# Causal attention inside a fused two-layer transformer kernel: who sends the row maxima, in which order the matmuls are issued, and how masks and V copies are cut

### Which function is being tuned?

```python
# layer 0, x is (1, 1024, 512)
q = _apply_rope(q, cos, sin)
k = _apply_rope(k, cos, sin)
scores = jnp.einsum('bhqd,bhkd->bhqk', q, k) / jnp.sqrt(jnp.asarray(hd, x.dtype))
causal = jnp.tril(jnp.ones((T, T), bool))
scores = jnp.where(causal, scores, jnp.asarray(-jnp.inf, x.dtype))
attn = jax.nn.softmax(scores, axis=-1)
y = jnp.einsum('bhqk,bhkd->bhqd', attn, v)
...
# layer 1
k_h = jnp.repeat(k, GROUP_SIZE, axis=1)
v_h = jnp.repeat(v, GROUP_SIZE, axis=1)
scores = jnp.einsum('bhqd,bhkd->bhqk', q, k_h) / math.sqrt(HEAD_DIM)
causal = jnp.triu(jnp.ones((t, t), dtype=bool), k=1)
scores = jnp.where(causal[None, None], jnp.finfo(scores.dtype).min, scores)
attn = jax.nn.softmax(scores, axis=-1)
ctx = jnp.einsum('bhqk,bhkd->bhqd', attn, v_h)
```

### Which lines change?

Five things change in attention, in both layers. The DMA of a unit's maxima is issued by ScalarE, after its fifth exponential of the unit before, in place of SyncE, where it stood between the loads of queries and keys. The two value visits of a pair of key tiles follow each other with nothing between. One mask matmul covers a bank of one or two heads (384 for both layers in place of 512, over the same columns). How far the maxima run ahead is counted in matmul columns, and is 2500 columns more than two units; GpSimd's cutting of the maxima is placed by the same count between its triangle selects. GpSimd copies V once for both halves of a head group, not once for each. Besides, only the first two query loads and the first key load are issued ahead of attention; the others, and the load of x of layer 0, are issued at its start.

```diff
--- before.py
+++ after.py
@@ -17,6 +17,7 @@
 
 
 from contextlib import ExitStack
+from itertools import accumulate
 
 import numpy as np
 
@@ -196,7 +197,8 @@
         wo = [view(arena_f, 8192 * n, [KC, C]) for n in range(2)]
         adapter(nc, d, ad, x_loaded, x_tok, v_tok, w0_hl, x0_hl, arena_o, ident, gating, psum, stacked,
                 wo[0], wo_hl[0])
-        attention(nc, 0, att, stacked, arena_o, arena_p, arena_x, v_tok, v_grp, ident_b, maskb, psum)
+        attention(nc, 0, att, stacked, arena_o, arena_p, arena_x, v_tok, v_grp, ident_b, maskb, psum,
+                  (x_tok[:, :, :], d["x"].rearrange("(t p) c -> p t c", p=P), x_loaded))
         w1_raw = view(v_tok[:, :, :].rearrange("p t c -> p (t c)"), 0, [KC, C + 2 * P])
         finish_attention(nc, 0, d, x_loaded, x_tok, xT, ad["y"], arena_o, arena_s, w1_raw, wo[1],
                          wo_hl[0], yT_hl, ident, eps, psum, None, None)
@@ -583,8 +585,6 @@
 
             sp.wait_ge(turn_ready, turns.index(("V", NT - 1)) + 1)
             stacked.load_first(sp)
-            sp.dma_start(x_tok[:, :, :], d["x"].rearrange("(t p) c -> p t c", p=P))\
-                .then_inc(x_loaded, 16)
 
         @block.gpsimd
         def _(pool):
@@ -717,14 +717,13 @@
 
     def load_first(self, sp):
 
-        for u in range(NS):
-            self.load_q(sp, u)
-            if u % CH == 0:
-                self.load_k(sp, u // CH)
+        self.load_q(sp, 0)
+        self.load_k(sp, 0)
+        self.load_q(sp, 1)
 
 
 def attention(nc, layer, phase, stacked, arena_o, arena_p, arena_x, v_tok, v_grp, ident_b, maskb,
-              psum):
+              psum, x_load=None):
 
 
 
@@ -767,6 +766,17 @@
 
     lists = [entries(b) for b in range(NU + 1)]
     first_entry = [sum(len(x) for x in lists[:b]) for b in range(NU + 2)]
+
+    columns = [[0 if what == "T" else what[3] * len(what[1]) for what in x] for x in lists]
+    columns[NU][0] = 2500
+    reached = list(accumulate(n for x in columns for n in x))
+    unit_columns = [sum(x) for x in columns[0:NU]]
+    LEAD = unit_columns[0] + unit_columns[1] + 2500
+
+    def issued_by(u, slot):
+
+        done = sum(unit_columns[0:u]) + unit_columns[u] * slot // (4 * n_tiles[steps[u][0]])
+        return sum(1 for n in reached if n <= done + LEAD)
 
     def turn_entry(u):
         return first_entry[u + 1] + lists[u + 1].index("T")
@@ -793,26 +803,21 @@
 
         @block.sync
         def _(sp):
-            def load_max(u):
-                s = u % NS
-                sp.wait_ge(qk_taken, turn_entry(u) + 1)
-                sp.dma_start(q_st[KS:KM, s, :].rearrange("j (a q) -> j a q", q=P), mT[:, u % 2, :])\
-                    .then_inc(max_loaded[s], 16)
-
             if layer == 1:
                 stacked.wait_stored(sp)
-            for g in range(CH, NS):
+            stacked.load_q(sp, 2)
+            stacked.load_k(sp, 1)
+            stacked.load_q(sp, 3)
+            for g in range(2, NS):
                 stacked.load_k(sp, g)
-            load_max(0)
+            if x_load:
+                sp.dma_start(x_load[0], x_load[1]).then_inc(x_load[2], 16)
             for u in range(NU):
-                if u + 1 < NU:
-                    load_max(u + 1)
                 if u + NS < NU:
                     sp.wait_ge(scores_ready, first_exp[u + 1])
                     stacked.load_q(sp, u + NS)
                 g, c = divmod(u, CH)
                 if c == 1 and g + NS < NG:
-                    sp.wait_ge(scores_ready, first_exp[u + 1])
                     stacked.load_k(sp, g + NS)
 
         @block.tensor
@@ -836,14 +841,16 @@
                     if c == 0:
                         pe.wait_ge(k_loaded[g % NS], 48 * (g // NS + 1))
                 for n, r in enumerate(heads):
-                    end = width * (n + 1)
                     at = T * key_head(r) + 512 * kc
-                    last = pe.matmul(psum[:, bank, width * n:end],
+                    last = pe.matmul(psum[:, bank, width * n:width * n + width],
                                      q_st[0:KS, b % NS, 512 * r + P * i:512 * r + P * i + P],
-                                     k_st[0:KS, g % NS, at:at + width], start=True, stop=kc < c)
-                    if kc == c:
-                        last = pe.matmul(psum[:, bank, end - P:end], ident_b[:, :], maskb[:, :],
-                                         start=False, stop=True)
+                                     k_st[0:KS, g % NS, at:at + width], start=n == 0, stop=kc < c)
+                if kc == c:
+                    n = len(heads)
+                    last = pe.matmul(psum[:, bank, 0:width * n].rearrange("p (h k) -> p h k", h=n)
+                                     [:, :, width - P:width], ident_b[:, :],
+                                     maskb[:, :].rearrange("p (o k) -> p o k", o=1).broadcast_to([P, n, P]),
+                                     start=False, stop=True)
                 last.then_inc(qk_ready, 1)
 
             def scores(u, kt, p):
@@ -874,47 +881,43 @@
                 else:
                     pe.wait_ge(exp_ready, n + 2)
                 if kt == 0:
-                    pe.wait_ge(vg_ready, u + 1)
+                    pe.wait_ge(vg_ready, u // CH + 1)
                     if u:
                         pe.wait_ge(o_copied, u)
                 for r in range(R):
                     last = pe.matmul(psum[32 * r:32 * r + VW, 6, o:512],
-                                     v_grp[:, u % 2, kt, r if layer == 0 else 0, :],
+                                     v_grp[:, u // CH % 2, kt, r if layer == 0 else 0, :],
                                      pr[(n + r // 2) % NP_RING][:, r % 2, o:512],
                                      start=kt == 0, stop=kt == 4 * c + 3, tile_position=(0, 32 * r))
                 last.then_inc(pv_done, 2)
 
-            for b in range(2):
-                for n, what in enumerate(lists[b]):
-                    entry(first_entry[b] + n, b, what)
+            issued = 0
+
+            def maxima(u, slot):
+                nonlocal issued
+                while issued < issued_by(u, slot):
+                    b = next(x for x in range(NU + 1) if issued < first_entry[x + 1])
+                    entry(issued, b, lists[b][issued - first_entry[b]])
+                    issued += 1
+
+            maxima(0, 0)
             for u, kt in blocks[0:2]:
                 for p in range(2):
                     scores(u, kt, p)
             for u, (c, _) in enumerate(steps):
-                todo = lists[u + 2] if u + 2 <= NU else []
-                n_slots = 4 * n_tiles[c]
-                issued = 0
-
-                def maxima(slot):
-                    nonlocal issued
-                    while issued < (len(todo) if u + 2 == NU else len(todo) * slot // n_slots):
-                        entry(first_entry[u + 2] + issued, u + 2, todo[issued])
-                        issued += 1
-
                 at = blocks.index((u, 0))
                 for n in range(0, n_tiles[c], 2):
                     ahead = blocks[at + n + 2:at + n + 4]
                     for k, (au, akt) in enumerate(ahead):
                         for p in range(2 - k):
                             scores(au, akt, p)
-                            maxima(4 * n + 2 * k + p + 1)
+                            maxima(u, 4 * n + 2 * (2 * k + p) + 1)
                     values(u, n)
-                    maxima(4 * n + 5)
                     values(u, n + 1)
-                    maxima(4 * n + 7)
+                    maxima(u, 4 * n + 6)
                     if ahead:
                         scores(*ahead[1], 1)
-                    maxima(4 * n + 8)
+                    maxima(u, 4 * n + 8)
 
         @block.scalar
         def _(act):
@@ -934,11 +937,19 @@
                 act.wait_ge(pv_done, first_exp[u + 1])
                 act.copy(o_raw[:, g, 512 * c:512 * c + 512], psum[:, 6, :]).then_inc(o_copied, 1)
 
+            def load_max(u):
+                act.wait_ge(qk_taken, turn_entry(u) + 1)
+                act.dma_start(q_st[KS:KM, u % NS, :].rearrange("j (a q) -> j a q", q=P), mT[:, u % 2, :])\
+                    .then_inc(max_loaded[u % NS], 16)
+
+            load_max(0)
             for u in range(NU):
                 for b in range(2 * n_tiles[steps[u][0]]):
                     exp(u, b)
                     if u and b == 3:
                         copy_o(u - 1)
+                    if u + 1 < NU and b == 4:
+                        load_max(u + 1)
             copy_o(NU - 1)
 
         @block.vector
@@ -976,14 +987,12 @@
 
         @block.gpsimd
         def _(pool):
-            def load_v(u):
-
-                n = n_tiles[steps[u][0]]
-                g = steps[u][1]
-                if u >= 2:
-                    pool.wait_ge(pv_done, first_exp[u - 1])
-                pool.tensor_copy(v_grp[:, u % 2, 0:n, 0:kr, 0:D],
-                                 v_tok[:, 0:n, vw * g:vw * g + vw]
+            def load_v(g):
+
+                if g >= 2:
```

(21 more changed lines are left out.)

### Where does the old version spend its time?

The page is one execution under the profiler, slowest core; times in us unless marked ns, Lnnn a source line. Parts: engine busy times, 40 slices in busy tenths (PEclk is TensorE's granted clock), DMA queues, the critical chain, the costliest instruction groups (busy, mean ns, idle before and its releaser), DMA issues. The chain is left out here.

```text
span 1217.8 us, 14933 instructions
## 1 busy us (share of the span) xinstructions
PE 993.2 (82%) x5462; PEld 511.4 (42%) x5462; DVE 684.9 (56%) x1177; ACT 482.3 (40%) x750; POOL 283.4 (23%) x545
## 2 busy tenths in 40 slices
PE   7889564976887897888869488888888887979998
PEld 5557511322322232265536322233223322857766
DVE  6875071645654665367557476556656661845554
ACT  4322202533544454622352115435454455246740
POOL 2552041122211212202235311122122212201400
PEclk9989855888988888898789659889898888989999
DMA  8220430111101010020012401010000000032101
GB/s 292 82 92 24 95 111 33 24 31 53 31 24 53 14 28 2 1 87 1 1 38 66 129 14 25 24 34 21 21 28 27 15 1 1 36 130 71 49 19 52
DMA packets 42235, 57.13 MB, mean 47 GB/s; under 512 B 7280, under 2 KB 30384, under 8 KB 41392
## 3 DMA queue, kind: packets, MB, share of 16 engines
q1 hardware_dynamic: 42160, 56.14, 15.5%
HBM read 43.41 MB, written 12.32 MB: 46 GB/s over the span
## 5 line engine op out<-in xcount | busy, mean ns | idle before, releaser
L974 DVE TENSOR_REDUCE mx<-psum 128x1 f32<-128x512 f32 (+3 forms) x640 | 379.7, 634 | 286.4 <-PE psum L845 222.2
L863 PE MATMUL psum<-arena_s 99*128 99x512 bf16 (+3 forms) x768 | 210.6, 362 | 96.7 <-DMA arena_s<-mT 54.1
L927 ACT ACTIVATE arena_p<-psum 128x1024 f32<-128x1024 f32 x192 | 175.1, 954 | 238.0 <-PE psum L863 237.7
L841 PE MATMUL psum<-arena_s 96*128 96x512 bf16 (+3 forms) x768 | 253.0, 372 | 17.2 <-DMA arena_s<-k_parts 12.4
L927 ACT ACTIVATE arena_x<-psum 128x512 f32<-128x512 f32 (+1 forms) x192 | 120.8, 676 | 177.1 <-PE psum L863 177.0
L841 PEld LDWEIGHTS psum<-arena_s 96*128 96x128 bf16 x768 | 77.1, 105 | 173.6 <-DVE mx L974 88.3
L863 PEld LDWEIGHTS psum<-arena_s 99*128 99x128 bf16 x768 | 57.1, 103 | 198.1 <-ACT arena_p L927 67.0
L881 PE MATMUL psum<-arena_p,v_grp 128*32 128x512 f32 (+1 forms) x768 | 111.9, 666 | 27.3 <-POOL arena_p L1021 27.3
L845 PE MATMUL psum<-maskb,ident_b 128*128 128x128 bf16 x512 | 118.1, 249 | 0.0
L257 PE MATMUL psum<-x_h,w 128*128 128x512 f32 x224 | 88.8, 460 | 10.9 <-DVE w L474 7.8
L1021 POOL TENSOR_SCALAR_AFFINE_SELECT arena_p<-arena_p 128x256 f32<-128x256 f32 x128 | 49.7, 406 | 168.1 <-ACT arena_p L927 168.1
(11 more groups left out here) (202 smaller groups left out, 1239.0 us busy)
## 6 DMA issues: line engine op xcount, KB each, us to landing
q_parts<-arena_p SPq DMA_DIRECT2D x48, 128.0 KB
arena_s<-q_parts SPq DMA_DIRECT2D x32, 192.0 KB, 3.0
ff_raw<-in_w_in SPq DMA_DIRECT2D x11, 512.0 KB, 3.5
arena_s<-q_parts SPq DMA_DIRECT2D x32, 128.0 KB, 3.0
k_parts<-arena_p SPq DMA_DIRECT2D x30, 128.0 KB
arena_w<-in_w SPq DMA_DIRECT2D x12, 256.0 KB, 6.3
arena_s<-k_parts SPq DMA_DIRECT2D x8, 384.0 KB
ff_wd_raw<-in_w_down SPq DMA_DIRECT2D x1, 2560.0 KB, 11.9
```

Of the source, the lines that this page charges most:

```text
L841: last = pe.matmul(psum[:, bank, width * n:end], q_st[0:KS, b % NS, 512 * r + P * i:512 * r + P * i + P], k_st[0:KS, g % NS, at:at + width ...
L863: last = pe.matmul(psum[:, 2 * (n % 2) + t, o:512], k_st[0:KM, g % NS, at:at + P], q_st[0:KM, u % NS, 512 * r + o:512 * r + 512], start=Tr ...
L927: act.activation(pr[n % NP_RING][:, :, o:512], psum[:, 2 * (n % 2):2 * (n % 2) + 2, o:512], ACT.Exp, scale=scale).then_inc(exp_ready, 1)
L974: dve.tensor_reduce(mx[:, b % 2, kc, col:col + 4 * len(heads) - 3:4], src, AX, ALU.max)\
```

### How long did it take before?

| | |
|---|---|
| time, median of 3 runs | 1223.14 us (1223.1 to 1231.58) |
| the profiled execution's own time, and its span | 1219.56 us, 1217.8 us |
| TensorE matmul (PE) busy over the span | 993.2 us (82%) |
| VectorE (DVE) busy | 684.9 us (56%) |
| ScalarE (ACT) busy | 482.3 us (40%) |
| GpSimd (POOL) busy | 283.4 us (23%) |
| mean granted TensorE clock, as a share of full | 0.868 |
| PE busy and granted clock, 380 to 480 us (attention of layer 0) | 81.81 us, 0.86 |
| PE busy and granted clock, 830 to 880 us (attention of layer 1) | 43.46 us, 0.86 |

### What happened to the run time?

Faster: a run takes 10.0% less time than it did.

The changed kernel takes 1097.46 us (median of 4 runs, 1095.61 to 1101.11), the kernel before 1223.12 us beside it. The ratio is 0.900, with a 95% interval of 0.894 to 0.906: faster by 126 us, about three times the 40 us that were forecast.

| stretch | before, us | after, us | difference |
|---|---|---|---|
| up to the first maxima of layer 0 | 150.6 | 152.3 | +1.7 |
| opening of layer 0: first maxima to first scores | 45.3 | 26.2 | -19.1 |
| main part of layer 0: first scores to last value | 328.5 | 292.0 | -36.5 |
| from there to the first maxima of layer 1 | 172.7 | 166.9 | -5.8 |
| opening of layer 1 | 22.3 | 25.9 | +3.6 |

A forecast was written before the change was run, and what follows sets the result against it. The prediction took TensorE to set the pace, working or waiting for a link of the softmax chain. Gains of 25, 15 and 14 us less 14 us made 40 us, so 1182 us, with a range of 1148 to 1214.

The forecast's parts named there:

- The clock: TensorE's granted clock, 0.868 on average, may rise a little as long waits vanish; nothing was counted for it.
- The waits for the maxima's DMA: TensorE's scores waiting for the DMA of the maxima: 37.4 us to fall to about 12 us, 25 us gained.
- The opening of layer 0: Openings some 4 us longer, since the turn of the second unit's maxima now precedes the first scores.
- GpSimd's triangles: TensorE's values waiting for GpSimd's triangles: 27.3 us to fall to about 12 us, 15 us gained.
- Value visits in pairs: Pairing value visits saves 0.15 us of switching from narrow matmuls to a full one, 96 times, about 14 us.
- The waits for ScalarE: TensorE's waits for ScalarE, 38.3 us before, take back about 10 us as scores come in thicker bursts.
- The mask matmuls: Fewer mask matmuls on TensorE over the same columns give next to nothing.
- the other side that was named: ScalarE and GpSimd each stall TensorE 1 to 2 us in each of 32 units, near 1240 us; slower: chance 0.08.

### Why was the prediction wrong, and what in it was right?

The main cause of the 126 us is the order at the edge of each pair of units (a pair is a short unit of 4 key tiles and the long one of 8 behind it). Counting the maxima's lead in columns, 2500 more than two units, and placing GpSimd's cutting by the same count, moves the cutting and the turn of the maxima ahead of the short unit's first value visit. Put into the kernel before by itself, this one part took it to 1147.08 us, a ratio of 0.940 where the whole change has 0.900. In layer 1 it removed two stalls of TensorE in every pair (1.80 us for GpSimd's triangles and 1.76 us for the maxima's DMA), and with the stalls went the time at half clock, 7.7 to 14.2 us in each pair but one (3.4 us). Taken away from the changed kernel (with the maxima's DMA on SyncE's queue in both kernels), the same part cost 55.8 us, 1164.63 against 1108.84.

The 124 us between the two profiles come out thus. In the two main parts of attention, from the first scores of a layer to its last value visit, the lead and GpSimd's order are worth 73.2 us; the masks, the V copies, the other queue and small shifts in the places of the maxima, which differ together between two kernels with the value visits apart, 13.5 us; and the paired value visits 15.8 us. The opening of layer 0 gives 19.1 us more, the stretch between the layers 5.8, and layer 1's opening takes 3.6 back.

Point by point:

- **The clock. "I count nothing for it" was the step that failed.** The forecast saw a mean granted clock of 0.868 and let it stand. In the two main parts the stretches at half clock fell from 173.2 us (88.9 and 84.3) to 78.1 us (63.0 and 15.1). Of the 102.5 us gained there, 40.6 are idle time of TensorE and 61.9 are busy time. With the lead and GpSimd's order alone put into the kernel before, which leaves every matmul as it was, the busy time fell by 38.8 us, the best measure of the clock here; 95.5 us less at half clock, in 87.4 us of which TensorE was busy, can give some 44 us at most, if a matmul takes twice as long there (a value visit of 1.06 us took 1.94). The paired values make 12.2 us of the other 23.1 us of busy time. Shown with a stall made on purpose: with a stall of 2.4 us put back at the edge of each pair, and no DMA in it, a pair of layer 1 grew from 31.1 to 33.6 us where the clock stayed up, to 35.0 us with 3.4 us at half clock and to 36.1 us with 5.9 us. The Trainium skill, TensorE: Matmul & The Clock Gate, section "What's actually happening", says that the gate passes 1.2 or 2.4 GHz by how busy the array has been recently. The trace agrees: after the change the clock goes to half at the waits of 3.8 to 8 us in layer 0 and behind one of 1.6 us near the end of each layer, and is full from the second to the sixth pair of layer 1, where no wait is longer than 0.82 us.
- **The waits for the maxima's DMA, 37.4 to 12 us expected: wrong in the place, and wrong in the size.** In layer 1 they went altogether (13.0 us to none). In layer 0's pairs they grew, from 24.3 us to 33.0, so both layers together gained 4.3 us and not 25: the maxima now leave a few microseconds behind the key loads of 768 KB, and their last packet moves 9.3 to 11.3 us after the issue in place of 1.6. With those key loads left out in layer 0, so that it computes with wrong keys, one run of the kernel took 1059.36 us, all its undisturbed pairs 31.1 us, and the half clock between them vanished. Nothing in the forecast asked what the earlier DMA would meet.
- **The opening of layer 0, forecast as 4 us longer for both layers together.** It became 19.1 us shorter; only layer 1's grew, by 3.6 us (by 3.9 with the lead alone, which is the forecast's own reason). The waits had been read from 200 us on, and the largest of them, 16.7 us, ended at 195.9 us. The cause is the queue: with the maxima back on SyncE's queue, behind keys and x, the opening took 43.6 us in place of 26.2.
- **GpSimd's triangles, 15 us expected: right in size.** These waits fell from 28.1 to 13.7 us, 14.4 us. But they did not shrink evenly: the order alone, with V copied as before, removed all those at the first triangles of the short units (27.3 us), and the 13.7 us are nearly all new (0.8 before), 16 waits for the last triangle of a long unit, which now stands behind the cutting.
- **Value visits in pairs, 14 us expected: right.** With maxima between the two visits again the kernel took 14.4 us more.
- **The waits for ScalarE, 10 us more expected: wrong sign.** They fell from 38.6 to 22.2 us.
- **The mask matmuls, next to nothing expected: not shown.** They were not tried by themselves. Two kernels that both have the lead in columns and the value visits apart, one with the masks per head, V copied for each unit and SyncE's queue, the other without, have TensorE busy for 490.4 and 479.5 us over the main parts, with nearly the same time at half clock (77.7 and 80.5 us). The masks are the only matmuls that differ, so they are the likely cause of most of these 10.9 us, close to the 12.2 us of busy time that the paired values save.
- **Not in the forecast at all:** 5.8 us between the layers. Only two query loads and one key load now stand in the queue ahead of the last stores of queries in layer 1's projection, where ScalarE's longest wait for those stores fell from 14.00 to 7.76 us. The kernel with only the lead changed, which keeps the early loads, has 173.3 us in this stretch, the kernels with the loads moved 166.1 to 168.1 us. It was not tried by itself.

Of the other side that was named, stalls of 1 to 2 us in each of 32 units from the new duties of ScalarE and GpSimd, a small part came: GpSimd's last triangle of a long unit, behind the cutting, makes TensorE wait 0.82 us once in a pair (1.6 us in a layer's last). The waits for ScalarE fell. And GpSimd's first triangle of a short unit could be delayed by 3.64 us of useless work before TensorE waited 0.24 us for it in most pairs.

### What carries over to other kernels?

Where the granted clock is below full in a stage that TensorE bounds, price a stall by its length and the half clock behind it: in this kernel a stall of 2.4 us cost 3.9 us on average. Look at the one edge of the loop where several engines run dry at once, and ask in what order each in-order engine meets the work that others wait for; counting the lead in matmul columns, and not in entries of uneven length, and taking every engine's order from the same count moved such an edge out of the way. Before a small transfer is sent earlier, look at which bulk loads it will then meet: a queue of its own took it past a backlog here (17.4 us), but beside loads in flight it still needed 9.3 to 13.5 us in place of 1.6.

### What did the runs show of the hardware that was not expected?

- Six waits of 2.4 us in the same layer of one kernel went with 3.4 us at half clock four times, with 6.8 us once and with none once.
- A 12 KB DMA had moved its last packet 1.6 us after its issue, but 9.3 us after it when it was issued 6 us behind 768 KB on the other queue, with a DMA share of only 0.20 in between; beside 2048 KB at a share of 0.7 it was 13.5 us.
- An engine off the path hid a delay entirely up to about 3.4 us (3.64 less 0.24) and passed on the rest one for one: 1.43 us of clears on GpSimd changed nothing, 3.64 us made waits of 0.24 us, and 5.85 us made 2.4 us.
